# A state-space decoder layer on eight cores: the rounding of the z weights ahead of a batch's exponentials, their low part behind the gate multiplication, and silu ahead of the square

## The chip, the cores and the metric

The program runs on all 8 cores of one Trainium2 chip. Each core computes 8 of 64 sequences (512 of 4096 tokens) with the same instructions and its own copy of the weights; the cores exchange nothing. The metric is the device time in microseconds (us) of the slowest core, as the median of several executions. PE is TensorE, DVE is VectorE, ACT is ScalarE, POOL is GpSimd, SP is SyncE.

## What is computed

One decoder layer in float32, three blocks, each with a residual and a layer norm. The change lies in the first, a selective state-space mixer:

```
xn   = rms(x) * norm_w                                 # 64 sequences x 64 tokens x 256
z, xc, B, C, dt = split(xn @ in_proj_w.T)              # 3072, 3072, 128, 128, 48 columns
xc   = silu(conv_b + causal conv over 4 tokens of xc)
h_t  = exp(A dt_t) h_{t-1} + B_t x_t ;  y_t = C_t h_t + D x_t      # 48 heads of 64, state 128
y    = rms(y) * inner_norm_w * silu(z)
x    = layernorm(x + (x + y @ out_proj_w.T))
```

Cross attention (32 heads of 8 columns) and a gated feed-forward block with dequantised integer weights (256 to 704 to 256) follow.

## The kernel before

The 48 heads are worked in 24 pairs, k = 0 to 23; a pair has 128 of the 3072 channels, and a core's 512 tokens lie along the free axis. There is no planner: each engine has one queue in an order written by hand, and semaphores join the queues. A product in near-float32 precision is made of three matmuls: of each operand there is a rounded part and the rest (its low part). Only ACT rounds (`round_wx`, `round_zh`); the low parts are subtracted on POOL (`rest_wx`) and DVE (`rest_zh`).

PE's queue in iteration k: `gate_in(k)` (z of pair k, six matmuls into one PSUM bank, behind the gate multiplication of pair k-1, since the bank is read there, and behind `rest_zh(k)`), `scan(k)`, `initial(k)` (the initial state's part, with the last third of the z weights), `to_tokens(k+1)` (transposes), `conv_in(k+3)`, two differences of the next batch where there is one, `out_proj(k-1)`, two more differences.

The decay matrices are exponentials of differences of cumulative sums. They are made in batches of four pairs: behind pairs 1, 5, 9, 13 and 17 PE makes four difference products and ACT four exponentials (`decay`, line 795). The exponential's table (`LN_EXP`) and that of silu (`SILU`) are different ones, so ACT loads the one ahead of the exponentials (line 922) and the other behind them (line 894). The third difference waits for the first exponential, whose bank it takes.

ACT's queue in iteration k: behind a batch the last two exponentials and the load of silu's table; then `round_zh(k+1)` (line 789), `square(k-1)` (line 878, for the root mean square), `silu_z(k)` (line 882, in place in PSUM), `round_wx(k+5)`, in some iterations the rounding of feed-forward weights, `tokens(k+1)` (silu, line 872), `conv(k+3)` (line 803); ahead of a batch the table load and the first two exponentials.

DVE's queue in iteration k: `rest_zh(k+1)` (line 1085), ce = initial product times decays (line 1113), y = scan + ce (line 1119), the gate multiplication yz = y times weight times silu(z) (line 1127), in pairs 8, 10, 12 and 14 the low part wl of feed-forward weights (line 1133), in pairs 15, 17 and 20 the dequantising of down weights (line 1103), in pairs 17, 19 and 22 their low part (line 1096), the conv's other three taps for pair k+3 (line 1077) and their edge (line 1081), in pairs 2 to 5 the rotation of the attention keys (lines 1058 and 1061).

POOL's queue in iteration k: `rest_wx(k+5)` (line 1315), the mask and skip term of pair k+2 (gd, line 1331; ahead of it, every fourth pair, dd), its product with the exponentials (e_sb, line 1339), the sum of squares (ssq, line 1398); once each, at pair 21, the doubling of x (line 1413).

SP issues all large loads in order; the z weights have three buffers, and the load for pair k+3 waits for `rest_zh(k)`.

Of the kernel before, what the change touches and what calls it, by code (L numbers as in the profile page):

```python
# [32 lines left out]
PAIRS = HEADS // 2  # L33
# [64 lines left out]
def program(nc, d, out):  # L98
    ctx = ExitStack()
    with ctx:  # L100
# [165 lines left out]
        def batch_after(k):  # L266

            j = k - BATCH_AT
            return range(j + BATCH, j + 2 * BATCH) if j % BATCH == 0 and j + 2 * BATCH <= PAIRS else range(0)
# [508 lines left out]
        def _(act):  # L778
            def round_wx(k):
                act.wait_ge(s[f"wx_in{k % X_RAW}"], 16 * (k // X_RAW + 1))  # L780
                if k >= X_SPLIT:
                    act.wait_ge(s["p_x"], k - X_SPLIT + 1)
                act.activation(wx[:, k % X_SPLIT, 0], wx_raw[:, k % X_RAW], ACT.Copy).then_inc(s["wx_hi"], 1)  # L783

            def round_zh(k):
                act.wait_ge(s[f"zr_in{k % Z_RAW}"], 16 * (k // Z_RAW + 1))
                if k >= 2:
                    act.wait_ge(s["p_init"], k - 1)
                act.activation(zh[:, k % 2, 0], zr_raw[:, k % Z_RAW], ACT.Copy).then_inc(s["zh_hi"], 1)  # L789

            def decay(k):
                act.wait_ge(s["diff"], k + 1)
                if k >= E_RING:
                    act.wait_ge(s["p_in"], k - E_RING + 1)
                act.activation(e_sb[:, k % E_RING].rearrange("p h t s -> p (h t s)"), diff_bank(k), ACT.Exp  # L795
                               ).then_inc(s["decay"], 1)

            def conv(k):

                act.wait_ge(s["p_x"], k + 1)  # L800
                if k >= PRE:
                    act.wait_ge(s["p_xt"], k - PRE + 1)
                act.activation(acc[:, k % PRE], x_bank(k), ACT.Identity, scale=par[:, k, C_W + TAPS - 1:C_W + TAPS],  # L803
                               bias=par[:, k, C_CB:C_CB + 1]).then_inc(s["conv"], 1)
# [62 lines left out]
            def tokens(k):  # L867

                act.wait_ge(s["p_xt"], k + 1)
                if k >= 2:  # L870
                    act.wait_ge(s["p_in"], k - 1)
                act.activation(xt[:, k % 2], b_xt.rearrange("p (t c) -> p t c", c=P), ACT.Silu).then_inc(s["xt"], 1)  # L872

            def square(k):
                act.wait_ge(s["y"], k + 1)
                if k >= 2:
                    act.wait_ge(s["ssq"], k - 1)
                act.activation(sq[:, k % 2], y[:, k % 2], ACT.Square).then_inc(s["sq"], 1)  # L878

            def silu_z(k):  # L880
                act.wait_ge(s["p_z"], k + 1)
                act.activation(b_z, b_z, ACT.Silu).then_inc(s["sz"], 1)  # L882
# [7 lines left out]
            for k in range(PAIRS):  # L890
                if k >= 1 and len(batch_after(k - 1)):
                    for i in batch_after(k - 1)[2:]:
                        decay(i)
                    act.preload_act_table_set(SILU)
                if 2 <= k + 1 < PAIRS:
                    round_zh(k + 1)
                if k >= 1:
                    square(k - 1)
                if k:
                    silu_z(k)  # L900
                if k + W_AHEAD < PAIRS:
                    round_wx(k + W_AHEAD)
                if k in W_AT:

                    kt, u = divmod(W_AT.index(k), 2)
                    act.wait_ge(s["raw_in"], 16 * 2 * KT)
                    act.activation(wh[:, kt, u], raw[:, kt, u], ACT.Copy, bias=-128.0).then_inc(s["w_hi"], 1)
                if k - 1 in WD_AT:
                    i = WD_AT.index(k - 1)
                    act.wait_ge(s["wd"], i + 1)  # L910
                    act.activation(wd_h[:, 2 * i:2 * i + 2], w_d[:, 2 * i:2 * i + 2].bitcast(F32), ACT.Copy
                                   ).then_inc(s["wd_hi"], 1)
                if k + 1 < PAIRS:
                    tokens(k + 1)
                if k + PRE < PAIRS:
                    conv(k + PRE)
                if KEY_TR_AT <= k < KEY_TR_AT + CT:
                    c = k - KEY_TR_AT
                    act.wait_ge(s["k_tr"], c + 1)
                    act.activation(k_t[:, :, c], bank[0].rearrange("p (t k) -> p t k", k=P), ACT.Copy).then_inc(s["k_sb"], 1)  # L920
                if len(batch_after(k)):
                    act.preload_act_table_set(LN_EXP)  # L922
                    for i in batch_after(k)[:2]:
                        decay(i)
# [72 lines left out]
        def _(dve):  # L997
# [67 lines left out]
            def key_rope(t):  # L1065
                dve.wait_ge(s["k_raw"], 2)
                rope(k_raw[:, t], t, krt, kru, "krope_t", "krope_u", trig)
# [15 lines left out]
            def rest_zh(k):  # L1083
                dve.wait_ge(s["zh_hi"], k + 1)
                dve.tensor_tensor(zh[:, k % 2, 1], zr_raw[:, k % Z_RAW], zh[:, k % 2, 0].bitcast(F32),  # L1085
                                  ALU.subtract).then_inc(s["zh_lo"], 1)
# [7 lines left out]
            def rest_down(i):  # L1094
                dve.wait_ge(s["wd_hi"], i + 1)
                dve.tensor_tensor(wd_l[:, 2 * i:2 * i + 2], w_d[:, 2 * i:2 * i + 2].bitcast(F32),
                                  wd_h[:, 2 * i:2 * i + 2].bitcast(F32), ALU.subtract).then_inc(s["wd_lo"], 1)

            def down_weights(i):

                dve.wait_ge(s["fw_in"], 16 * (2 + WD_PIECES))
                for c in (2 * i, 2 * i + 1):
                    ins = dve.scalar_tensor_tensor(w_d[:, c].bitcast(F32), raw_d[:, c], -128.0, sd[:], ALU.add, ALU.mult)
                ins.then_inc(s["wd"], 1)

            for k in range(PAIRS):
                if 2 <= k + 1 < PAIRS:
                    rest_zh(k + 1)
                dve.wait_ge(s["p_init"], k + 1)
                dve.wait_ge(s[f"eb_in{k // 2 % 2}"], 32 * (k // 4 + 1))  # L1110
                if k >= 1:
                    dve.wait_ge(s["y"], k)
                dve.tensor_tensor(ce[:], b_init, eb[:, k // 2 % 2, k % 2], ALU.mult).then_inc(s["ce"], 1)  # L1113
                dve.wait_ge(s["ce"], k + 1)
                if k == 0:
                    dve.wait_ge(s["p_in"], 1)
                if k >= 2:
                    dve.wait_ge(s["sq"], k - 1)
                dve.tensor_tensor(y[:, k % 2].rearrange("p (t b s) -> p t b s", b=2, s=S),  # L1119
                                  y_banks[:, :, 0:TILES * S].rearrange("p b (t s) -> p t b s", s=S),  # L1120
                                  ce[:].rearrange("p (t b s) -> p t b s", b=2, s=S), ALU.add).then_inc(s["y"], 1)

                dve.wait_ge(s["y"], k + 1)
                dve.wait_ge(s["sz"], k + 1)
                if k >= 2:
                    dve.wait_ge(s["p_out"], k - 1)
                dve.scalar_tensor_tensor(yz[:, k % 2], y[:, k % 2], par[:, k, C_IW:C_IW + 1], b_z, ALU.mult,  # L1127
                                         ALU.mult).then_inc(s["gate"], 1)
                if k - 1 in W_AT:

                    kt, u = divmod(W_AT.index(k - 1), 2)
                    dve.wait_ge(s["w_hi"], W_AT.index(k - 1) + 1)
                    dve.scalar_tensor_tensor(wl[:, kt, u], raw[:, kt, u], -128.0, wh[:, kt, u].bitcast(F32), ALU.add,
                                             ALU.subtract).then_inc(s["w_lo"], 1)
                if k in WD_AT:
                    down_weights(WD_AT.index(k))
                if k - 2 in WD_AT:
                    rest_down(WD_AT.index(k - 2))
                if k + PRE < PAIRS:
                    taps(k + PRE)  # L1140
                if k == 0:
                    dve.wait_ge(s["trig_a"], 2)
                    dve.tensor_scalar(trig[:, 2], trig[:, 1], -1.0, None, ALU.mult).then_inc(s["trig_d"], 1)
                    dve.wait_ge(s["trig_d"], 11)
                if KEY_AT <= k < KEY_AT + TILES:
                    key_rope(k - KEY_AT)
# [388 lines left out]
```

## Time and profile before

| what | value |
|---|---|
| median of 3 runs | 305.94 us (305.88 to 306.19) |
| profiled execution | 305.43 us |
| its span on the slowest core (7) | 303.6 us |
| spans of the eight cores | 296.3 to 303.6 us |
| busy, core 7: PE, DVE, ACT, POOL | 266.3, 216.4, 159.3, 166.4 us |

The span runs from the first to the last instruction of a core; the profiled execution's own time is 1.83 us longer than the longest span. Busy time is an average over stages: the pairs of the mixer, on which the change bears, lie between about 34 and 207 us on core 7; attention and feed-forward follow. Where nothing else is said, rows are of core 7.

### The profile page before, as it was taken

The numbers are of one execution on the slowest core, as the hardware profiler recorded it, in microseconds if no ns is written. First come the engines' busy times: TensorE is split into PE (matmuls) and PEld (weight loads), VectorE is DVE, ScalarE is ACT, GpSimd is POOL, SyncE is SP. The second block draws the span as 40 slices with busy tenths as digits, with TensorE's granted clock in tenths as the row PEclk, the third lists the DMA queues.
The fourth block names the chain that finished last, engine by engine and source line by source line (L and its number), as shares of the span: only waits on it lengthen the run. The fifth ranks groups of instructions, "written<-read, shape, count | busy, mean of one in ns | idle before, by whom it ended". The sixth has DMA issues, their size and how long they took to land.

```text
span 303.6 us, 6107 instructions; the slowest of 8 cores (296.3 to 303.6 us)
## 1 busy us (share of the span) xinstructions
PE 266.3 (88%) x2282; PEld 212.8 (70%) x2282; DVE 216.4 (71%) x381; ACT 159.3 (52%) x288; POOL 166.4 (55%) x157
## 2 busy tenths in 40 slices
PE   0898689979899999999989999799689989899991
PEld 0776556856688768868767788588576766899981
DVE  0689375999889959996998899553875466455463
ACT  2466648634874696478447845223344452724430
POOL 0598924877579839974966599354498000000000
PEclk9999669999999999999999999799979867799997
DMA  5932875555538354341515140000000000000011
GB/s 149 205 97 52 148 153 173 170 124 165 145 71 212 110 158 98 95 137 60 153 56 154 27 138 19 1 3 0 2 0 2 2 0 2 0 2 1 2 36 35
DMA packets 21831, 23.97 MB, mean 79 GB/s; under 512 B 6850, under 2 KB 18886, under 8 KB 21802
## 3 DMA queue, kind: packets, MB, share of 16 engines
q1 hardware_dynamic: 20522, 22.29, 28.4%
q10 hardware_dynamic: 1280, 1.30, 1.7%
q8 instruction: 18, 0.29, 0.4%
q14 instruction: 11, 0.09, 0.1%
HBM read 22.75 MB, written 0.82 MB: 78 GB/s over the span
## 4 chain that ended last, share of the span: by engine, by line
PE 54%; DVE 23%; issue 8%; ACT 6%; DMA 6%; SPq 2%; POOL 1%; POOLq 0%; DVEq 0%; ACTq 0%
PE psum L397 25%; PE psum L499 7%; DVE acc L1077 4%; PE psum L476 4%; PE psum L694 3%; PE psum L705 3%; PE psum L718 2%; DMA ident<-k_ident 2%; PE psum L451 2%; DMA eb<-ec_rows 2%; DVE yz L1127 2%; PE psum L681 2%; DVE y L1119 2%; DVE ce L1113 2%; ACT L922 2%
## 5 line engine op out<-in xcount | busy, mean ns | idle before, releaser
L1077 DVE SCALAR_TENSOR_TENSOR acc<-psum,par,acc 128x504 f32<-128x504 f32 (+2 forms) x72 | 52.7, 732 | 4.2 <-ACT acc L803 2.3
L499 PE MATMUL psum<-wo_raw,yz 128*128 128x256 f32 x192 | 45.3, 379 | 0.0
L397 PE MATMUL psum<-xh,zh 128*128 128x512 f32 x96 | 38.4, 441 | 5.5 <-DVE yz L1127 5.5
L1315 POOL TENSOR_TENSOR wx<-wx_raw,wx 128x256 fp32r<-128x256 f32 x24 | 17.8, 747 | 41.2 <-ACT wx L783 41.1
L499 PEld LDWEIGHTS psum<-wo_raw,yz 128*128 128x128 f32 x192 | 36.2, 189 | 5.6
L1311 POOL TENSOR_TENSOR rl<-rl,mhalf 128x1 f32<-128x1 f32 (+2 forms) x7 | 4.7, 676 | 63.9 <-DVE rl L1175 63.9
L1398 POOL TENSOR_TENSOR ssq<-ssq,sq 128x512 f32<-128x512 f32 x23 | 34.3, 1492 | 9.2 <-ACT sq L878 9.2
L397 PE MATMUL psum<-xh,wx 128*128 128x512 f32 x96 | 36.8, 425 | 1.2 <-DVE acc L1081 1.2
L1331 POOL TENSOR_TENSOR gd<-g_sb,dd 128x512 f32<-128x512 f32 x24 | 34.2, 1427 | 0.5
L1339 POOL TENSOR_TENSOR e_sb<-e_sb,gd 128x512 f32<-128x512 f32 x24 | 32.1, 1336 | 2.7 <-ACT e_sb L795 0.9
L882 ACT ACTIVATE psum<-psum 128x512 f32<-128x512 f32 x24 | 14.0, 582 | 29.1 <-PE psum L397 29.1
L803 ACT ACTIVATE acc<-psum,par 128x512 f32<-128x512 f32 x24 | 18.7, 779 | 19.2 <-PE psum L397 19.1
L1113 DVE TENSOR_TENSOR ce<-psum,eb 128x512 f32<-128x512 f32 x24 | 16.4, 685 | 15.9 <-PE psum L397 10.9
L397 PEld LDWEIGHTS psum<-xh,zh 128*128 128x128 f32 x96 | 19.0, 198 | 11.2 <-issue 7.5
L1085 DVE TENSOR_TENSOR zh<-zr_raw,zh 128x384 fp32r<-128x384 f32 x24 | 18.8, 785 | 10.5 <-ACT zh L789 10.5
L872 ACT ACTIVATE xt<-psum 128x512 f32<-128x512 f32 x24 | 14.3, 594 | 16.9 <-PE psum L451 16.8
L476 PEld LDWEIGHTS psum<-e_sb,xt 64*64 64x64 f32 x768 | 14.5, 145 | 12.0 <-issue 8.8
L397 PEld LDWEIGHTS psum<-xh,wx 128*128 128x128 f32 x96 | 18.6, 194 | 5.2 <-issue 1.4
L397 PE MATMUL psum<-ch,zh 128*128 128x512 f32 x48 | 21.4, 445 | 0.0
L1202 DVE TENSOR_REDUCE mx<-psum 128x8 f32<-128x512 f32 x16 | 10.6, 685 | 14.3 <-PE psum L694 14.1
L476 PE MATMUL psum<-e_sb,xt 64*64 64x64 f32 x768 | 18.0, 236 | 2.9 <-ACT xt L872 2.9
L397 PE MATMUL psum<-xl,zh 128*128 128x512 f32 x48 | 19.7, 410 | 0.0
(183 smaller groups left out, 630.6 us busy)
## 6 DMA issues: line engine op xcount, KB each, us to landing
eb<-ec_rows SPq DMA_DIRECT2D x24, 256.0 KB, 4.2
zr_raw<-zr SPq DMA_DIRECT2D x24, 192.0 KB, 3.4
wx_raw<-wx SPq DMA_DIRECT2D x24, 128.0 KB, 3.6
wo_raw<-wo SPq DMA_DIRECT2D x24, 128.0 KB, 2.2
raw_d<-f_wd SPq DMA_DIRECT2D x3, 256.0 KB, 3.3
raw<-f_wg SPq DMA_DIRECT2D x2, 352.0 KB, 3.2
raw<-f_wu SPq DMA_DIRECT2D x2, 352.0 KB, 5.1
out<-xo SPq DMA_DIRECT2D x4, 128.0 KB, 1.8
```

Source lines behind the costliest of these rows:

```text
L397: last = pe.matmul(into, lhs, rhs, start=i == 0, stop=i == len(parts) - 1)
L476: last = pe.matmul(y_banks[h * HP:(h + 1) * HP, b, t * S:(t + 1) * S], xt[r, k % 2, t, h * HP:(h + 1) * HP], e_sb[r, k % E_RING, h, t], st ...
L499: last = pe.matmul(b_o[t // 2][:, t % 2 * D:(t % 2 + 1) * D], yz[:, k % 2, t * P:(t + 1) * P], wo_raw[:, k % O_RAW], start=k == 0 and t % ...
L803: act.activation(acc[:, k % PRE], x_bank(k), ACT.Identity, scale=par[:, k, C_W + TAPS - 1:C_W + TAPS], bias=par[:, k, C_CB:C_CB + 1]).then ...
L872: act.activation(xt[:, k % 2], b_xt.rearrange("p (t c) -> p t c", c=P), ACT.Silu).then_inc(s["xt"], 1)
L1077: dve.scalar_tensor_tensor(a3[:, :, j:S], x3[:, :, 0:S - j], par[:, k, TAPS - 1 - j:TAPS - j], a3[:, :, j:S], ALU.mult, ALU.add).then_inc( ...
L1085: dve.tensor_tensor(zh[:, k % 2, 1], zr_raw[:, k % Z_RAW], zh[:, k % 2, 0].bitcast(F32), ALU.subtract).then_inc(s["zh_lo"], 1)
L1113: dve.tensor_tensor(ce[:], b_init, eb[:, k // 2 % 2, k % 2], ALU.mult).then_inc(s["ce"], 1)
L1315: pool.tensor_tensor(wx[:, k % X_SPLIT, 1], wx_raw[:, k % X_RAW], wx[:, k % X_SPLIT, 0].bitcast(F32), ALU.subtract).then_inc(s["wx_lo"], 1)
L1331: pool.tensor_tensor(gd[:, k % 2], spread(g_sb[:], 1, 2), spread(dd[:, k % BATCH], 2, TILES), ALU.add).then_inc(s["gd"], 1)
L1339: pool.tensor_tensor(e_sb[:, k % E_RING], e_sb[:, k % E_RING], gd[:, k % 2], ALU.mult).then_inc(s["m"], 1)
L1398: pool.tensor_tensor(ssq[:], ssq[:], sq[:, k % 2], ALU.add).then_inc(s["ssq"], 1)
```

## The change

Three steps are moved; no operation, tile or size is added or taken away.

- ACT: `round_zh(k+2)` is issued at the end of iteration k if a batch follows pair k (k = 1, 5, 9, 13, 17), ahead of the load of the exponential's table. The call `round_zh(k+1)` of the following iteration is left out in return. All other iterations keep it where it was.
- ACT: in the iteration behind a batch (2, 6, 10, 14, 18) `silu_z(k)` comes ahead of `square(k-1)`.
- DVE: in every iteration `rest_zh(k+1)` goes from the head, ahead of ce, to the place behind the gate multiplication.

```diff
@@ ScalarE, loop over pairs
-                if 2 <= k + 1 < PAIRS:
+                if 2 <= k + 1 < PAIRS and not len(batch_after(k - 1)):
                     round_zh(k + 1)
-                if k >= 1:
+                if k >= 1 and len(batch_after(k - 1)):
+                    silu_z(k)
                     square(k - 1)
-                if k:
+                elif k:
+                    square(k - 1)
                     silu_z(k)
...
                 if len(batch_after(k)):
+                    round_zh(k + 2)
                     act.preload_act_table_set(LN_EXP)
                     for i in batch_after(k)[:2]:
                         decay(i)
@@ VectorE, loop over pairs
             for k in range(PAIRS):
-                if 2 <= k + 1 < PAIRS:
-                    rest_zh(k + 1)
                 dve.wait_ge(s["p_init"], k + 1)
...
                 dve.scalar_tensor_tensor(yz[:, k % 2], y[:, k % 2], par[:, k, C_IW:C_IW + 1], b_z, ALU.mult,
                                          ALU.mult).then_inc(s["gate"], 1)
+                if 2 <= k + 1 < PAIRS:
+                    rest_zh(k + 1)
                 if k - 1 in W_AT:
```

## Rows read from the trace of the kernel before

**Rows 1.** View of cores: span and mean granted TensorE clock.
```profile
core 0: 298.1 us, clock 0.959
...
core 1: 302.9 us, clock 0.938
...
core 7: 303.6 us, clock 0.937
```

**Rows 2.** Waits of core 7: waiting line, releaser: total us, times, longest.
```profile
DVE zh L1085 <- ACT zh L789: 10.5, 5, 2.9
...
PE psum L397 <- DVE yz L1127: 5.5, 4, 2.0
...
PE psum L397 <- ACT e_sb L795: 2.3, 4, 0.6
```

**Rows 3.** Timeline behind pair 9, ScalarE and PE: start, us, engine, line [idle before].
```profile
105.23 0.78 ACT L803 ACTIVATE acc<-psum,par 128x512 f32<-128x512 f32 x1 [1.01 <-PE psum L397]
...
106.03 1.28 ACT L922 ACT_TABLE_LOAD   x1
...
107.97 0.98 PE L397 MATMUL psum<-dmv,sta 84*128 84x512 f32 x2 [0.58 <-ACT e_sb L795]
...
110.91 0.53 ACT L789 ACTIVATE zh<-zr_raw 128x384 fp32r<-128x384 f32 x1
...
111.34 0.62 ACT L878 ACTIVATE sq<-y 128x512 f32<-128x512 f32 x1
```

**Rows 4.** Timeline of pair 12, three engines.
```profile
121.50 0.58 PE L397 MATMUL psum<-xh,zh 128*128 128x512 f32 x1
...
124.79 0.69 DVE L1113 TENSOR_TENSOR ce<-psum,eb 128x512 f32<-128x512 f32 x1 [0.23 <-PE psum L397]
...
126.24 0.75 DVE L1127 SCALAR_TENSOR_TENSOR yz<-y,par,psum 128x512 f32<-128x512 f32 x1
...
126.48 1.27 POOL L1339 TENSOR_TENSOR e_sb<-e_sb,gd 128x512 f32<-128x512 f32 x1
...
126.90 1.60 DVE L1133 SCALAR_TENSOR_TENSOR wl<-raw,wh 128x704 fp32r<-128x704 int32 x1
...
127.95 0.58 PE L397 MATMUL psum<-xh,zh 128*128 128x512 f32 x1
```

**Rows 5.** Line 1085 by itself: times run, shortest, median, longest in ns.
```profile
L1085 DVE TENSOR_TENSOR zh<-zr_raw,zh x24: 544/552/2302, 25.7 to 193.2; 128x384 fp32r<-128x384 f32 x24
```

**Rows 6.** Timeline of pair 4, three engines.
```profile
68.14 1.34 POOL L1331 TENSOR_TENSOR gd<-g_sb,dd 128x512 f32<-128x512 f32 x1
...
68.25 1.65 DVE L1085 TENSOR_TENSOR zh<-zr_raw,zh 128x384 fp32r<-128x384 f32 x1
...
70.99 1.27 POOL L1398 TENSOR_TENSOR ssq<-ssq,sq 128x512 f32<-128x512 f32 x1
...
71.26 0.75 DVE L1127 SCALAR_TENSOR_TENSOR yz<-y,par,psum 128x512 f32<-128x512 f32 x1
...
72.16 0.47 PE L397 MATMUL psum<-xh,zh 128*128 128x512 f32 x1 [0.69 <-DVE yz L1127]
```

**Rows 7.** Timeline of pairs 21 and 22 on core 7.
```profile
188.84 1.89 POOL L1413 TENSOR_TENSOR r<-xa 128x1024 f32<-128x1024 f32 x1
...
188.85 2.30 DVE L1085 TENSOR_TENSOR zh<-zr_raw,zh 128x384 fp32r<-128x384 f32 x1
...
193.41 0.47 PE L397 MATMUL psum<-xh,zh 128*128 128x512 f32 x1 [2.04 <-DVE yz L1127]
...
199.51 0.75 DVE L1127 SCALAR_TENSOR_TENSOR yz<-y,par,psum 128x512 f32<-128x512 f32 x1
...
200.41 0.47 PE L397 MATMUL psum<-xh,zh 128*128 128x512 f32 x1
```

**Rows 8.** Timeline of core 1, VectorE, pair 21.
```profile
186.90 0.55 DVE L1085 TENSOR_TENSOR zh<-zr_raw,zh 128x384 fp32r<-128x384 f32 x1
```

**Rows 9.** Busy time by stage, core 7; the column behind POOL is the granted clock.
```profile
190.00:201.00 11.00, 8.96 (x67) 6.83 (x66) 6.39 (x9) 3.54 (x7) 3.16 (x3) 0.84 0.01 1
```

## The prediction

> **What bounds the kernel now.** I read the view of cores first. The same instructions take 298.1 us on core 0 at a mean granted clock of 0.959, 302.9 on core 1 at 0.938 and 303.6 on core 7 at 0.937 [rows 1]; core 7 sets the time, and core 1 is 0.7 us behind it, so a change has to be summed for both. The profiled execution took 305.43 us around its span of 303.6; the median of the runs is 305.94, 0.51 more. About 0.2% (0.6 us) is what a measurement can tell from no change.
>
> Then the waits [rows 2]. TensorE (PE) waits for VectorE's gate multiplication 5.5 us in 4 places and for ScalarE's exponentials 2.3 us in 4; VectorE waits 10.5 us in 5 places for ScalarE's rounding of the z weights. That last and largest number is idle time of an engine; whether it matters must be read in one of its places.
>
> Such a place is the batch behind pair 9 [rows 3]. ScalarE ends conv at 105.23 + 0.78 = 106.01 and loads the exponential's table at 106.03, with no gap: this queue is full here. PE stands 0.58 us until the first exponential and starts the second pair of difference products at 107.97. VectorE's long wait follows, ended by the rounding at 110.91. But VectorE's next product (ce) needs PE's initial product anyway, and the gate it leads to has over a microsecond before PE asks for it. So the rounding is late where nobody on the path waits, and is to be moved to a place where PE does.
>
> In a plain iteration, that of pair 12 [rows 4], PE starts the gate's input product at 121.50 and the next at 127.95, 6.45 us later, without idling. VectorE starts ce 3.29 after PE's start and the gate (yz) 4.74 after it; the gate ends at 126.99, and 0.15 later PE could go on (the distance in [rows 6]: 71.26 + 0.75, then 72.16). That leaves 127.95 - 127.14 = 0.8 us of slack. PE bounds; VectorE is close.
>
> **Part 1, rounding ahead of the exponentials.** It moves one activation past a table load, four exponentials and a second load. Its own occupation is 111.34 - 110.91 = 0.43 us [rows 3]. Everything behind it on ScalarE's queue at that place is 0.43 later: load, first exponential, PE's second pair of difference products, and then the whole PE queue, which nothing gives back, because PE bounds the following iterations. Four batches show that PE wait already [rows 2]; the fifth (behind pair 5) is held by VectorE's ce now, and becomes ScalarE's once VectorE is earlier (part 3). 5 x 0.43 = **+2.15**. Bounds: 0 if PE had other work (it stands), 0.53 a batch with the activation's whole length. Its input is there: the transfer is asked for three pairs ahead.
>
> **Part 2, silu before square** in the iteration behind a batch. It brings silu forward by one square. The gate behind it waits for ce and y as well, and has slack there: **0**. If PE had waited for that gate, it would be worth at most the 0.62 of one square [rows 3] five times, 3.1; no wait of PE on silu is in the list.
>
> **Part 3, the low part behind the gate.** The instruction (rest below) reads two tiles in SBUF. Its duration is 544 ns at least, 552 in the median, 2302 at most [rows 5]: what stretches it is read in [rows 6]. It starts at 68.25, while POOL is in an addition from 68.14 to 69.48, and ends at 69.90, 0.42 after POOL's end. So it waits until POOL's instruction is over and then runs. The Trainium skill ("SBUF — State Buffer", section "Who interferes with whom") states the rule: a VectorE instruction with two SBUF inputs and a GpSimd one that reads SBUF exclude each other for the whole instruction, whoever starts second waiting. The trace agrees with it by that 0.42, and it speaks against this change, which puts such an instruction between the gate and PE; without it the pace term below would be 0 and the sum 1.5 smaller.
>
> *Where VectorE bounds (pairs 3 to 5, with the keys' rotation in its queue).* Now rest stands ahead of ce and takes 1.65. Behind the gate of pair 4 it would start 0.66 after the gate's start (the distance of 126.24 and 126.90 in [rows 4]), at 71.92; POOL's sum of squares ends at 72.26, so rest ends at 72.68 and takes 0.76. That saves 0.9 in each of two iterations, **-1.8**. Bounds: -3.3 if three rests ran at 0.55; 0 if POOL's next instruction were in the way again.
>
> *Where PE bounds.* Rest now adds to the path from gate to PE. Unstretched, 0.47 of the slack of 0.8 is used and it costs nothing. But for pair 12 it would start at 126.90, inside POOL's multiplication of 126.48 to 127.75 [rows 4]; it ends 0.42 later, at 128.17, and PE starts at 128.32 instead of 127.95: +0.37. POOL's own queue will run a little earlier, no longer delayed by rest in its old place; I take 0.3. POOL's phase follows from ScalarE's rounding of the x weights behind PE's product, so the pattern repeats: pairs 7, 8, 11, 12 and 19, 5 x 0.3 = **+1.5**. (Right behind a batch, ce starts earlier and PE's slack covers it; pairs 15, 16 and 20 to 22 come next.) Bounds: 0, and 5 x 0.9 (a whole POOL instruction, 1.27 in [rows 6], less the 0.35 of slack that is left) = 4.5.
>
> *Queued behind rest on VectorE*: the low part of the feed-forward weights (wl), the dequantising of the down weights and the taps. Pairs 15 and 20 have dequantising, so there VectorE's queue, started by PE through ce, sets the end, and has one rest more than before: 2 x 0.55. At pair 22 the gate already sets PE's start (199.51 + 0.75, PE at 200.41 [rows 7]): rest adds 0.47. Together **+1.5**. For wl (pairs 8, 10, 12, 14), which itself waits for POOL (1.60 in [rows 4]): if it follows rest without giving way, the taps come 0.1 later than PE can use in two of them, **+0.2**; if POOL gets in between, up to 1.27 in each of four, 5.1.
>
> *Core 7 alone.* At pair 21 rest and a POOL addition started within 0.01 us: on core 7 rest lost and took 2.30 [rows 7], on core 1 it won and took 0.55 [rows 8]. Behind the gate this race is gone: **-1.75**. PE's idle of 2.04 ahead of 193.41 goes too, and the granted clock of 0.84 between 190 and 201 us [rows 9] may return to 1.00, worth at most 11 x 0.16 = 1.8; I take 1.5.
>
> *Transfers.* SP's load of the z weights waits for rest, now some 2.1 us later (124.79 to 126.90 [rows 4]); behind it stand the loads of x weights, exponential rows and out weights. It is asked for three pairs ahead, 3 x 6.45 us, so **0**; without that cover it would be the move itself, 2.1.
>
> **The sum.** Core 1: 2.15 - 1.8 + 1.5 + 1.5 + 0.2 = +3.55, 302.9 to 306.45. Core 7: 3.55 - 1.75 - 1.5 = +0.3, 303.9. The slowest core would be one like core 1: 306.45 - 303.6 = +2.85, that is 308.3 on the profiled time and 308.8 on the median of the runs. I predict **308.5**.
>
> **Rivals.**
> *The port is free behind the gate* (the faster side). Most rests of before did not wait (median 552 ns). Then pace costs 0, VectorE's stretch gives 3.3 and core 1 has 2.15 - 3.3 + 1.5 + 0.2 = +0.55, 303.45; core 7 is below it. The span ends at 303.45, the time at about 305.5 to 305.8, and lower if POOL also lets the dequantising pairs through (-1.1). It decides from where rests behind gates average under 0.6 us. Against it stands POOL's multiplication at just that place [rows 4].
> *wl gives way to POOL.* Up to 5.1, less slack, in place of 0.2: about 310.5. For it: POOL's next instruction is already waiting when rest ends. Against: rest and wl follow each other without a wait between.
> *The clock of the last stretch.* Cores 0 and 1 differ by 4.8 us at clocks 0.959 and 0.938 [rows 1]. If the shift of the mixer's end leaves cores like 1 as well off as core 0, core 7 with +0.3 sets the time: about 306, or 304.5 if its other terms are small.
> *Only the idle moves*, and gains and losses cancel: 305.9.
>
> **How the numbers follow.** The forecast 0.52, wl giving way 0.14, the port free 0.17 (half of it faster, a third no change), the clock 0.10 (most of it faster or no change), cancelling 0.07. Faster 0.18, same 0.13, slower 0.69. The range goes from the port-free case, 305.2, to wl giving way, 310.6; the forecast's own is 307 to 310.
>
> **What would show it.** In the changed profile: PE's wait for the exponentials near 1.0 us in five places instead of 0.58 in four; VectorE's wait for the rounding gone; rest behind the gate at about 1.2 us and PE's starts 6.7 us apart in pairs 7, 8, 11, 12; starts under 7 us apart in pairs 3 to 5; core 7's 2.30 gone. The prediction is wrong if rest stays at 0.55 behind the gate, if PE's wait at a batch does not grow, or if the granted clock behind the mixer changes more than these terms.

## The result, and the profile after

The changed kernel takes 312.7 us (median of 4 runs, 312.24 to 314.51), the kernel before 306.06 in the same comparison: a ratio of 1.0228, 95% interval 1.0186 to 1.0269, 6.6 us slower. The forecast was 308.5 with a range to 310.6: right in sign, outside in size. Ratios here and below compare fast executions alone, so they are not exactly the quotients of the medians beside them.

The profiled execution of the changed kernel took 312.89 us. Its view of cores answers to [rows 1]:

```profile
core 1: 305.1 us, clock 0.954
...
core 5: 311.1 us, clock 0.944
...
core 7: 306.8 us, clock 0.955
```

Core 7, the slowest before, is no longer it; core 5 is. What lies behind the mixer differs from core to core by several microseconds in every run, so the kernels are compared here by the mixer. Core 1 shows why: its mixer grew by 6.9 us and its span only by 2.2, since what follows its last gate product took 107.7 us before and 102.6 after. A *step* k is the distance from PE's first weight load for the gate's input product of pair k to the one of pair k+1, and the median over the eight cores is shown. In plain pairs of the kernel before it is 6.44 to 6.47 us, so a longer one names its own place.

| step | before | after | E1 | E2 | E3 | E4 | E6 | E7 |
|---|---|---|---|---|---|---|---|---|
| 3, 4 (rotation) | 8.49, 7.37 | 7.44, 6.61 | 8.18, 7.36 | 7.83, 6.61 | 7.44, 6.61 | 7.44, 6.61 | 7.44, 6.61 | 7.44, 6.61 |
| 5, 17 (batch) | 8.37, 8.47 | 8.78, 8.90 | 8.78, 8.78 | 8.37, 8.48 | 8.79, 8.87 | 8.78, 8.90 | 8.79, 8.89 | 8.78, 8.78 |
| 7, 19 (plain) | 6.44, 6.44 | 6.45, 6.45 | 6.45, 6.45 | 6.80, 6.78 | 6.45, 6.45 | 6.45, 6.45 | 6.45, 6.45 | 6.45, 6.45 |
| 9, 13 (batch, behind wl) | 8.70, 8.71 | 10.23, 10.23 | 8.88, 8.88 | 9.82, 9.82 | 8.88, 8.88 | 9.01, 9.01 | 8.90, 8.89 | 8.79, 8.78 |
| 11, 15 (behind wl) | 6.44, 6.45 | 7.58, 7.58 | 6.45, 6.45 | 7.99, 7.99 | 6.45, 6.45 | 7.07, 7.06 | 6.45, 6.45 | 6.46, 6.45 |
| 16 (behind dequantising) | 7.92 | 7.79 | 7.44 | 7.80 | 6.75 | 7.80 | 7.92 | 6.72 |
| 20, 21 (dequantising) | 6.45, 6.35 | 7.21, 7.65 | 6.45, 7.71 | 7.30, 7.65 | 6.45, 6.04 | 7.22, 7.64 | 7.22, 7.64 | 7.00, 7.44 |
| 22 | 5.52 | 5.94 | 5.51 | 5.94 | 5.54 | 5.93 | 5.94 | 5.93 |
| pair 2 to pair 23 | 148.1 | 154.3 | 149.3 | 154.6 | 145.3 | 150.75 | 149.3 | 147.6 |

Added up, the steps' medians give 147.3 us before and 154.2 after; the last row is larger for the kernel before because single cores lose time there in other places (147.2 to 150.6 by core). Of the 6.9 us by which the steps of the changed kernel exceed those of before (with step 8, 6.45 to 6.59), 5.3 lie in 9, 11, 13 and 15, the iterations that follow those with the low part of the feed-forward weights (wl) on VectorE; their batches account for 0.3 of it. Steps 20 and 21 have 2.1 more, 3 and 4 have 1.8 less.

The waits of core 5 after, as in [rows 2]:

```profile
DVE ce L1114 <- PE psum L397: 24.2, 12, 3.6
...
PE psum L397 <- ACT e_sb L795: 5.0, 5, 1.0
...
PE psum L397 <- DVE acc L1084: 4.7, 6, 1.2
...
PE psum L397 <- DVE zh L1088: 2.5, 5, 1.7
```

VectorE's wait for the rounding (10.5 us) is gone, and turned into one for PE: ce now waits 24.2 us for the initial product. PE's wait for the exponentials doubled to 5.0 us, five times up to 1.0. PE waits 4.7 us for the conv's edge addition (acc, line 1084), six times, where core 7 of the kernel before had one such wait of 1.2 (in step 16); and 2.5 for the low part of the z weights, 1.7 of it in step 3, where only cores 3 and 5 have it.

Where those 4.7 come from, in iteration 8 and the beginning of 9 of the changed kernel, core 5 (start, duration, engine, line):

```profile
98.20 0.75 DVE L1128 SCALAR_TENSOR_TENSOR yz<-y,par,psum 128x512 f32<-128x512 f32 x1
...
98.86 0.55 DVE L1088 TENSOR_TENSOR zh<-zr_raw,zh 128x384 fp32r<-128x384 f32 x1
...
99.07 1.49 POOL L1342 TENSOR_TENSOR e_sb<-e_sb,gd 128x512 f32<-128x512 f32 x1
...
99.33 1.98 DVE L1136 SCALAR_TENSOR_TENSOR wl<-raw,wh 128x704 fp32r<-128x704 int32 x1
...
101.23 2.26 DVE L1080 SCALAR_TENSOR_TENSOR acc<-psum,par,acc 128x504 f32<-128x504 f32 x3
...
103.36 1.26 POOL L1334 TENSOR_TENSOR gd<-g_sb,dd 128x512 f32<-128x512 f32 x1
...
103.52 1.14 DVE L1084 TENSOR_TENSOR acc<-acc,par 128x24 f32<-128x24 f32 x1
...
104.81 0.47 PE L397 MATMUL psum<-xh,wx 128*128 128x512 f32 x1 [1.22 <-DVE acc L1084]
...
109.63 0.99 PE L397 MATMUL psum<-dmv,sta 84*128 84x512 f32 x2 [1.00 <-ACT e_sb L795]
```

The gate starts at 98.20, and rest (line 1088) at 98.86: it takes its shortest 0.55. So far the change is free. But POOL's e_sb has been issued at 99.07, while rest ran (it takes 1.49 instead of 1.27), and wl, issued at 99.33, ends 0.75 after e_sb's end: 1.98 us. The taps start at 101.23, and their edge, which has two SBUF operands itself, meets another POOL instruction (gd, 103.36) and takes 1.14. PE stands 1.22 us for it at 104.81. The exponentials' wait of 1.00 at 109.63 answers to the 0.58 of [rows 3].

That form, with rest let through, is the one of pairs 10 and 14 on all cores. In pair 12 on all cores, and in pair 8 on all but core 5, rest itself waits first, and VectorE then meets two POOL instructions (core 0, pair 8):

```profile
94.90 1.28 POOL L1342 TENSOR_TENSOR e_sb<-e_sb,gd 128x512 f32<-128x512 f32 x1
...
95.48 1.11 DVE L1088 TENSOR_TENSOR zh<-zr_raw,zh 128x384 fp32r<-128x384 f32 x1
...
96.13 1.61 POOL L1401 TENSOR_TENSOR ssq<-ssq,sq 128x512 f32<-128x512 f32 x1
...
96.51 1.98 DVE L1136 SCALAR_TENSOR_TENSOR wl<-raw,wh 128x704 fp32r<-128x704 int32 x1
```

In the kernel before, wl stood directly behind the gate and already waited for one POOL instruction in every place ([rows 4]: e_sb ends at 127.75, wl at 128.50, again 0.75 later). What the change adds is rest ahead of it. From the gate's start to wl's end the medians over the cores were 1.9 us in pair 8, 2.3 in pair 12 and 1.95 in pairs 10 and 14; they are now 3.7, 3.7 and 3.1. All four wl are alike, and rest has a longer median than in [rows 5]; the first line is from core 7 before, the others from core 5 after:

```profile
L1133 DVE SCALAR_TENSOR_TENSOR wl<-raw,wh x4: 1222/1291/1599, 99.5 to 142.1; 128x704 fp32r<-128x704 int32 x4
...
L1136 DVE SCALAR_TENSOR_TENSOR wl<-raw,wh x4: 1967/1975/1979, 99.3 to 146.9; 128x704 fp32r<-128x704 int32 x4
...
L1088 DVE TENSOR_TENSOR zh<-zr_raw,zh x24: 545/832/1654, 25.5 to 204.9; 128x384 fp32r<-128x384 f32 x24
```

Three iterations after pair 8, in pair 11, PE waits for rest itself: the late wl has made taps, ce and gate late, POOL is in e_sb when rest wants to start, and rest takes 1.65.

```profile
122.55 1.27 POOL L1342 TENSOR_TENSOR e_sb<-e_sb,gd 128x512 f32<-128x512 f32 x1
...
122.58 1.65 DVE L1088 TENSOR_TENSOR zh<-zr_raw,zh 128x384 fp32r<-128x384 f32 x1
...
124.29 0.50 PE L397 MATMUL psum<-xh,zh 128*128 128x512 f32 x1 [0.24 <-DVE zh L1088]
```

And at pair 20 the dequantising behind rest takes 2.92 for its two instructions, where it took 2.07 on core 0 of the kernel before; the taps for the last pair end late, so PE waits 1.32 for them ahead of the keys' transposes. The later starts of the gate's product wait for rest as foreseen from [rows 7]:

```profile
190.79 0.84 DVE L1088 TENSOR_TENSOR zh<-zr_raw,zh 128x384 fp32r<-128x384 f32 x1
...
191.30 1.48 POOL L1342 TENSOR_TENSOR e_sb<-e_sb,gd 128x512 f32<-128x512 f32 x1
...
191.56 2.92 DVE L1106 SCALAR_TENSOR_TENSOR raw_d<-raw_d,sd 128x256 f32<-128x256 int32 x2
...
194.41 2.26 DVE L1080 SCALAR_TENSOR_TENSOR acc<-psum,par,acc 128x504 f32<-128x504 f32 x3
...
196.94 0.66 PE L568 MATMUL psum<-ident,krt 128*128 128x128 f32 x4 [1.32 <-DVE acc L1084]
...
199.53 0.50 PE L397 MATMUL psum<-xh,zh 128*128 128x512 f32 x1 [0.21 <-DVE zh L1088]
...
205.47 0.50 PE L397 MATMUL psum<-xh,zh 128*128 128x512 f32 x1 [0.16 <-DVE zh L1088]
```

### The profile page after: what moved, and what is told of

It is laid out like the page before. It is cut to its first block, busy times and chain, and to the rows that moved or that the text cites. A ratio compares the mean times of both kernels' runs of the same rounds, so it can differ in the third digit from the quotient of the medians.

```text
span 311.1 us, 6107 instructions; the slowest of 8 cores (305.1 to 311.1 us)
## 1 busy us (share of the span) xinstructions
PE 267.6 (86%) x2282; PEld 212.7 (68%) x2282; DVE 218.8 (70%) x381; ACT 159.9 (51%) x288; POOL 165.8 (53%) x157
## 4 chain that ended last, share of the span: by engine, by line
PE 46%; DVE 31%; issue 7%; ACT 6%; DMA 5%; SPq 2%; POOL 1%; POOLq 0%; DVEq 0%; ACTq 0%
PE psum L397 22%; DVE acc L1080 6%; PE psum L499 4%; PE psum L694 4%; PE psum L476 3%; DVE zh L1088 3%; DVE y L1120 3%; DVE ce L1114 3%; PE psum L718 3%; DVE yz L1128 3%; PE psum L705 2%; DVE wl L1136 2%; ACT L925 2%; DMA ident<-k_ident 2%; PE psum L681 2%
## 5 line engine op out<-in xcount | busy, mean ns | idle before, releaser
L397 PE MATMUL psum<-xh,zh 128*128 128x512 f32 x96 | 37.3, 429 | 4.5 <-DVE zh L1088 2.5
L1114 DVE TENSOR_TENSOR ce<-psum,eb 128x512 f32<-128x512 f32 x24 | 16.5, 686 | 31.8 <-PE psum L397 24.2
L1401 POOL TENSOR_TENSOR ssq<-ssq,sq 128x512 f32<-128x512 f32 x23 | 33.0, 1434 | 8.8 <-ACT sq L878 8.8
L1334 POOL TENSOR_TENSOR gd<-g_sb,dd 128x512 f32<-128x512 f32 x24 | 33.3, 1386 | 0.5
L397 PEld LDWEIGHTS psum<-xh,zh 128*128 128x128 f32 x96 | 18.3, 191 | 10.9 <-DVE zh L1088 5.0
L949 ACT ACTIVATE pr<-pr 128x512 f32<-128x512 f32 x16 | 10.0, 630 | 20.3 <-DVE pr L1200 20.3
L1088 DVE TENSOR_TENSOR zh<-zr_raw,zh 128x384 fp32r<-128x384 f32 x24 | 19.9, 831 | 0.0
```

Of the source, the lines that this page charges most:

```text
L397: last = pe.matmul(into, lhs, rhs, start=i == 0, stop=i == len(parts) - 1)
L1334: pool.tensor_tensor(gd[:, k % 2], spread(g_sb[:], 1, 2), spread(dd[:, k % BATCH], 2, TILES), ALU.add).then_inc(s["gd"], 1)
L1401: pool.tensor_tensor(ssq[:], ssq[:], sq[:, k % 2], ALU.add).then_inc(s["ssq"], 1)
```

## The experiments

In what was written ahead of them, theory A is that weight work behind rest gives way to POOL, B that rest itself slows every gate, C that ScalarE's moves are the cost.

### E1: ScalarE's moves alone

```diff
 # against the changed kernel, VectorE
+                if 2 <= k + 1 < PAIRS:
+                    rest_zh(k + 1)
                 dve.wait_ge(s["p_init"], k + 1)
...
-                if 2 <= k + 1 < PAIRS:
-                    rest_zh(k + 1)
```

> Only the two moves on ScalarE (rounding ahead of the exponentials' table, silu ahead of square); the low part stays at the head of VectorE's iteration. All theories: each batch shifts TensorE's second difference products by 0.43 us, four or five times, and nothing gives it back, so +1.7 to +2.2 us over before: 307.8 to 308.3. Theory A (the weight work behind the low part gives way to GpSimd, which costs most of the 6.6 us) says no more than that. Theory C (ScalarE's move is the main cost) says 310 or more. TensorE's wait for the exponentials is to grow from 0.58 to 1.0 us.

Measured: 306.48 us against 304.43 on that chip, ratio 1.0089 (1.0053 to 1.0125). Steps 5 and 17 are 0.41 and 0.31 longer, 9 and 13 only 0.18 each, and step 21 is 1.36 longer. That last is not the race of [rows 7] and [rows 8]: rest wins it here on all eight cores (0.55), where three lost it before. It is the dequantising of pair 20, whose two instructions take 2.99 us; PE waits 1.36 for the edge behind them (core 0):

```profile
183.03 2.99 DVE L1106 SCALAR_TENSOR_TENSOR raw_d<-raw_d,sd 128x256 f32<-128x256 int32 x2
...
188.99 0.55 DVE L1088 TENSOR_TENSOR zh<-zr_raw,zh 128x384 fp32r<-128x384 f32 x1
...
189.12 0.66 PE L568 MATMUL psum<-ident,krt 128*128 128x128 f32 x4 [1.36 <-DVE acc L1084]
```

Rest stands at the head here, so ScalarE's moves alone, which shift POOL's queue, can bring the dequantising into POOL's way. C falls as the main cause: the time grew by 0.9% of 2.3%, and the steps by 1.6 us of 6.9.

### E2: VectorE's move alone

The kernel before, with `rest_zh(k + 1)` behind the gate as in the diff of the change; ScalarE untouched.

> Only the low part behind the gate; ScalarE's order as before. Theory A (weight work gives way): the six pairs with long steps stay, and the five batches at 0.43 go: 312.7 - 2.1 = 310.5. Theory B (the low part itself delays every gate product by its wait): the same sum of 310.5, but the extra time is spread evenly, TensorE's starts 6.7 us apart in pairs 7, 8, 11, 12 and 19. Theory C: 306 to 307.

Measured: 310.21 us, ratio 1.0178 (1.0112 to 1.0243), the expected size. Steps 7 and 19 do show B's pattern (6.80 and 6.78), but 9, 11, 13 and 15 hold 1.1 to 1.55 each. In the changed kernel, where ScalarE's order is another, 7 and 19 are 6.45. The mixer as a whole is as long as there (154.6 against 154.3): what ScalarE's moves cost at the batches they give back in 3, 7, 11, 15 and 19, so the two parts' losses do not add up.

### E3: the low part at the head where weight work follows

```diff
+            work = [k - 1 in W_AT or k in WD_AT or k - 2 in WD_AT for k in range(PAIRS)]
             for k in range(PAIRS):
+                if 2 <= k + 1 < PAIRS and work[k]:
+                    rest_zh(k + 1)
                 dve.wait_ge(s["p_init"], k + 1)
...
-                if 2 <= k + 1 < PAIRS:
+                if 2 <= k + 1 < PAIRS and not work[k]:
                     rest_zh(k + 1)
```

> The changed kernel, but in the nine pairs in which feed-forward weights are worked on VectorE (8, 10, 12, 14, 15, 17, 19, 20, 22) the low part is back at the head. Theory A: the wait of that work for a whole GpSimd instruction goes, and with it the long steps of pairs 9, 11, 13, 15 and 20 and 21: 312.7 - 5 to 6 = 306.7 to 307.7, the rest being ScalarE's batches (+2.1) less the gain of the rotation pairs (-1.8). Theory B: only a part of the pairs is relieved, 310 to 311.

Measured: 300.7 us against 304.43, ratio 0.9867 (0.9799 to 0.9936): faster than both kernels, and further than A expected. Steps 9, 11, 13, 15, 20 and 21 are cured but for the batches' 0.18; step 16 falls to 6.75, 1.2 below the kernel before, which was not foreseen: PE's wait of 1.2 for the edge there is gone. What is left, on the slowest core:

```profile
DVE ce L1117 <- PE psum L397: 24.0, 16, 3.8
...
PE psum L397 <- ACT e_sb L795: 5.0, 5, 1.0
...
PE psum L397 <- DVE acc L1084: 1.2, 1, 1.2
```

### E4: wl with one SBUF operand

```diff
-                    dve.scalar_tensor_tensor(wl[:, kt, u], raw[:, kt, u], -128.0, wh[:, kt, u].bitcast(F32), ALU.add,
-                                             ALU.subtract).then_inc(s["w_lo"], 1)
+                    dve.wait_ge(s["conv"], k + PRE + 1)
+                    dve.scalar_tensor_tensor(wl[:, kt, u].rearrange("p (a b) -> p a b", a=2),
+                                             raw[:, kt, u].rearrange("p (a b) -> p a b", a=2), -128.0,
+                                             spread(x_bank(k + PRE)[:, 0:HID // 2], 1, 2), ALU.add,
+                                             ALU.subtract).then_inc(s["w_lo"], 1)
```

> The changed kernel; in pairs 8, 10, 12 and 14 the instruction for the low part of the feed-forward weights has the same size and place but takes its second operand from the conv's PSUM bank instead of SBUF, so that it has one SBUF operand; the layer's output is then another one, because these low parts are wrong. Theory A, by way of the port: it no longer waits for GpSimd, 0.80 us instead of 1.97, the long steps of pairs 9, 11, 13 and 15 shrink by about 0.8 to 1.1 each: 312.7 - 3.5 = 309.2. If it is not the port (a slow instruction, or a queue effect of VectorE): still 1.9 to 2.0 us each and 312.7.

Measured: 306.52 us, ratio 1.0026 (0.999 to 1.0062) to before. The same instruction with 704 elements in the same place takes 0.88 instead of 1.97 us (line 1137: times run, shortest, median, longest):

```profile
L1137 DVE SCALAR_TENSOR_TENSOR wl<-raw,psum x4: 874/880/889, 96.5 to 140.7; 128x704 fp32r<-128x704 int32 x4
```

It runs inside a POOL instruction that started at 96.12 and is not held up by it (slowest core, pair 8):

```profile
95.47 1.11 DVE L1088 TENSOR_TENSOR zh<-zr_raw,zh 128x384 fp32r<-128x384 f32 x1
...
96.12 1.62 POOL L1404 TENSOR_TENSOR ssq<-ssq,sq 128x512 f32<-128x512 f32 x1
...
96.50 0.87 DVE L1137 SCALAR_TENSOR_TENSOR wl<-raw,psum 128x704 fp32r<-128x704 int32 x1
```

Rest still waits for POOL here (1.11), wl does not. Steps 9 and 13 shrink by 1.22, 11 and 15 by 0.52, 3.5 together, the figure expected. So it is the second SBUF operand that makes wl wait, not its length or its place. About 1.5 of the 5.0 us is left, 1.2 of it in steps 11 and 15, where rest still meets e_sb and takes 1.58 and PE waits for rest: this part is rest's own wait, theory B in two pairs.

### E6: the low part at the head in the four pairs with wl alone

E3 with `work = [k - 1 in W_AT for k in range(PAIRS)]`.

> The changed kernel, with the low part back at the head in the four pairs 8, 10, 12 and 14 alone. Theory A: the long steps of pairs 9, 11, 13 and 15 (10.24, 7.58, 10.23, 7.58 us) go back to 8.9, 6.45, 8.9 and 6.45, together 5.0 us less: 154.3 - 5.0 = 149.3 us between the gate products of pairs 2 and 23, a ratio of 1.005 to 1.01; pairs 16, 20, 21 stay at 7.8, 7.2 and 7.65, as the dequantising there still follows the low part. If the low part at the head also mends those, they come to 6.5 as well and it is 146.

Measured: 305.3 us against 305.63 there, ratio 1.001 (0.9983 to 1.0037); the mixer is at 149.3, to the tenth. Rest ahead of wl in four iterations accounts for 5.0 us of the change's loss; 16, 20, 21 and 22 stay long.

### E7: all weight work behind the taps

The blocks of wl, dequantising and wd_l move from ahead of `taps(k + PRE)` to behind it; everything else is the changed kernel.

> The changed kernel, with all weight work on VectorE (low parts and dequantising) behind the conv's taps instead of ahead of them. Theory A, in the form that the work is late for the taps and these for the conv product two iterations on: the taps no longer wait for a GpSimd instruction, so that the conv product is never late; the work delays ce of the next pair instead, by up to 0.8 us, of which 0.3 to 0.5 reach TensorE: 150 to 152 us between the gate products of pairs 2 and 23, a ratio of 1.01. If the wait only moves to ce at full length: 154, as in the changed kernel.

Measured: 303.16 us against 305.63, ratio 0.9941 (0.991 to 0.9972), better than expected: with this, the change as a whole gains 0.6%. The median mixer is only 0.5 us shorter than before; its slowest core takes 148.7 instead of 150.6. Timeline of pair 10:

```profile
109.82 2.28 DVE L1080 SCALAR_TENSOR_TENSOR acc<-psum,par,acc 128x504 f32<-128x504 f32 x3
...
112.13 0.27 DVE L1084 TENSOR_TENSOR acc<-acc,par 128x24 f32<-128x24 f32 x1
...
112.33 0.88 DVE L1138 SCALAR_TENSOR_TENSOR wl<-raw,wh 128x704 fp32r<-128x704 int32 x1
...
112.33 2.03 POOL L1401 TENSOR_TENSOR ssq<-ssq,sq 128x512 f32<-128x512 f32 x1
...
113.64 0.69 DVE L1114 TENSOR_TENSOR ce<-psum,eb 128x512 f32<-128x512 f32 x1 [0.43 <-PE psum L397]
```

wl comes directly behind the edge and runs at once; POOL's ssq, issued in the same 0.01 us, is the one that waits (2.03). Then ce follows, which has one SBUF operand, and it waits only for PE. The wait did not move to ce, as I had thought. On two of the eight cores POOL went first in pair 10: wl took 2.04 there, and their step 11 is 7.71 instead of 6.45.

### E5, E8, E9, E10, E11: other combinations

E5 is E3 with ScalarE's order of before; E8 the kernel before with rest behind the gate in pairs 2 to 5 alone; E9 is E8 with the weight work behind the taps; E10 the kernel before with only the weight work moved so; E11 is E9 with ScalarE's order of the change.

> As the run in which the low part stands at the head in the nine pairs with weight work and behind the gate in the others, but with ScalarE's order of before (no rounding ahead of the exponentials, square ahead of silu). All theories: the batches lose 0.41, 0.18, 0.17 and 0.4 us again (what the run of ScalarE's moves alone showed), so 1.2 us less between the gate products of pairs 2 and 23 than there: 145.3 - 1.2 = 144.1 us, a ratio of about 0.983 to before. If silu ahead of square and the early rounding are what lets the low part behind the gate work, it is slower than that run instead, 146 or more between those products.

> The kernel before, with the low part behind the gate in pairs 2 to 5 alone, where the keys' rotation fills VectorE's queue. All theories that accept the measured gain there: pairs 3 and 4 take 7.4 to 7.8 and 6.6 us instead of 8.49 and 7.37, nothing else moves: 1.4 to 1.8 us less, 146.3 to 146.7 between the gate products of pairs 2 and 23 where before has 147.3 to 150.6, ratio 0.99 to 0.995. If the gain there belongs to ScalarE's early rounding, nothing: 147.3 or more.

> The version that the measurements point to: the low part behind the gate in pairs 2 to 5 alone, the weight work on VectorE behind the taps, ScalarE's order of before. Theory A: the gain of the rotation pairs stays (1.5), the conv product of pair 16 is no longer late (another 1.2), pairs 9 and 13 are 0.2 shorter, and no batch is lengthened: 147.3 - 3.1 = 144.2 us between the gate products of pairs 2 and 23, a ratio of 0.98 to 0.985. If the gains are the same time counted twice: 145.8, as with the rotation pairs alone.

> The kernel before with nothing moved but the weight work, behind the taps. Theory A: only pairs 9, 13 and 16 get shorter, by 0.2, 0.2 and 1.2 us: 145.7 us between the gate products of pairs 2 and 23, ratio 0.99 to 0.995. If the wait turns up at ce instead: 147.3 as before.

> As the run with the rotation pairs and the work behind the taps, but with ScalarE's order of the change (rounding ahead of the exponentials, silu ahead of square). If rounding there costs 0.41 us a batch whatever stands around it: 144.2 + 1.6 to 2.0 = 146 us between the gate products of pairs 2 and 23. If part of it is given back, as the 0.17 us of pairs 9 and 13 in the run of ScalarE's moves suggests: 145 to 145.4.

| run | us, before there | ratio (interval) | pair 2 to 23 | expected |
|---|---|---|---|---|
| E5 | 301.36, 305.63 | 0.9897 (0.9852 to 0.9942) | 146.05 | 144.1 |
| E8 | 303.52, 305.63 | 0.9924 (0.9889 to 0.9959) | 145.9 | 146.3 to 146.7 |
| E9 | 304.1, 305.83 | 0.9989 (0.9951 to 1.0027) | 148.3 | 144.2 |
| E10 | 305.34, 305.83 | 1.003 (0.998 to 1.008) | 149.8 | 145.7 |
| E11 | 306.21, 305.83 | 1.0066 (1.0035 to 1.0097) | 149.5 | 145 to 146 |

E8 has steps of 7.83 and 6.61 in the rotation pairs: 1.4 of the 1.8 us gained there is VectorE's move. The other 0.4, in step 3, comes with ScalarE's moves (8.18 in E1, 7.44 in the changed kernel). Three of E8's cores took 147.7 to 152.2 us from pair 2 to pair 23; the median does not follow them. E5 loses 0.4 less at each batch than E3, but has 7.83, 6.80, 7.91 and 6.64 in steps 3, 7, 16 and 21 instead of 7.44, 6.45, 6.75 and 6.04: ScalarE's moves cost PE at the batch and shift POOL's queue so that later instructions of VectorE meet it less (the first dequantising of pair 15 takes 1.23 to 1.28 in E5, 0.80 to 0.83 in E3). How much of this is rounding and how much silu was not separated. E9, E10 and E11 missed: steps 11 and 15 are 6.92 (7.14 in E11), 21 and 22 7.9 and 6.9. There rest stands at the head of the iteration, so edge, wl and rest follow each other. Pair 10 of E9, slowest core:

```profile
113.90 0.52 DVE L1081 TENSOR_TENSOR acc<-acc,par 128x24 f32<-128x24 f32 x1
...
114.34 2.04 POOL L1400 TENSOR_TENSOR ssq<-ssq,sq 128x512 f32<-128x512 f32 x1
...
114.35 0.88 DVE L1137 SCALAR_TENSOR_TENSOR wl<-raw,wh 128x704 fp32r<-128x704 int32 x1
...
115.15 1.64 DVE L1085 TENSOR_TENSOR zh<-zr_raw,zh 128x384 fp32r<-128x384 f32 x1
...
116.71 0.68 DVE L1113 TENSOR_TENSOR ce<-psum,eb 128x512 f32<-128x512 f32 x1
```

The edge waits for e_sb (0.52), wl behind it runs at once, and rest then waits for the whole of ssq, 1.64; ce is late. In E7 edge and wl follow each other too, but rest stands elsewhere, and steps 11 and 15 lose nothing where wl runs at once.

## Why the prediction was wrong, step by step

**Rounding ahead of the exponentials**: right in kind, too large. PE's wait grew from 0.58 to 1.0 in five places. Steps 5 and 17 pay 0.41 and 0.43, as worked out (0.43). Steps 9 and 13 pay 0.18 in E1; there the conv product had been late by about 0.2 before (8.47 in E10, where the weight work is out of its way). Together 1.2 for these four, and up to 0.7 at pair 1, where the cores scatter, against 2.15 in the sum. What the prediction left out is that these moves also shift POOL's queue, which E1 and E2 show to cost or give back as much in other pairs.

**Silu before square**: 0 was taken; no wait of PE on silu appears. It wasn't tried alone.

**VectorE's rotation pairs**: -1.8 was forecast, -1.05 and -0.75 came. E8 has 1.4 of it without the rest of the change; that the sum fits to the tenth is partly luck, as 0.4 of it belongs to ScalarE's moves.

**The pace where PE bounds**: +1.5 was forecast, +0.2 came (step 8: 0.14; 7, 12 and 19: 0.03 or less). Rest does wait behind the gate (0.90, 1.11, 1.65 and 1.11 us in pairs 7, 8, 11 and 12 on core 0), so the rival in which the port is free falls; E2's 6.80 and 6.78 show that PE can pay for it. In the changed kernel gate and POOL come earlier than in [rows 4], and in pair 7 rest ends just ahead of PE's need; in pair 11 PE does wait for it, but behind a late wl.

**Weight work behind rest: the step that failed.** The prediction put it as "if it follows rest without giving way, the taps come 0.1 later than PE can use in two of them, +0.2". wl does give way, every time: it took 1.96 to 1.98 us in all four iterations on all cores, ended 1.2 to 1.8 us later behind its gate than before (medians over the cores), and steps 9, 11, 13 and 15 lost 1.35, 1.13, 1.35 and 1.13 more than with ScalarE's moves alone, together 5.0 (E6: 5.0). Of these, 3.5 are wl's own wait for POOL (E4) and 1.5 are left when it has none. The rival in which wl gives way was priced up to 5.1, the right size, but had a chance of 0.14 and was then cut by an assumed slack. The argument against it, that no wait stands between rest and wl, was the mistake: wl is issued only when rest is nearly through, and POOL, whose queue is full here, has issued its next instruction 0.26 to 0.39 us earlier. The Trainium skill ("SBUF — State Buffer", section "Who interferes with whom") says that whoever issues first has the port pair which VectorE and GpSimd share for its whole instruction. The trace agrees: wl takes 1.98 us behind a POOL instruction issued 0.26 us ahead of it (99.07 and 99.33). On core 1 the mixer lost 3.4 us more than the 3.55 of the sum: 4.8 from this term and 0.9 from dequantising and pair 22, less 1.0 for the rounding and 1.3 for the pace, which were put too high.

**Dequantising**: the 2 x 0.55 was mis-sized. Pair 15 cost nothing (step 16 is 0.12 shorter). Steps 20 and 21 cost 2.1: 0.8 in step 20, and 1.3 in step 21 by the same kind of wait, 2.92 us for pair 20's two instructions. E3 cures both, but E1, which has rest at the head in pair 20 too, loses 1.36 in step 21: there POOL's phase decides, and not rest's place alone. **Pair 22**: +0.47 was forecast, +0.42 came.

**Core 7 alone**: from pair 2 to pair 23 it went from 150.6 to 154.4 us, where core 1, which had won its race, went from 147.3 to 154.2: 3.1 less of a loss, where 1.75 + 1.5 was forecast. The race of pair 21 is gone, and the granted clock between 190 and 201 us, 0.84 in [rows 9], is 1.00 on this core. That one core no longer stood out made no difference, because all others came up to it.

**The clock of the last stretch**, a rival: the mean granted clock of cores 1 and 7 rose from 0.938 and 0.937 to 0.954 and 0.955, and after the last gate product the slowest core took 105.6 us instead of 107.7. It hid a part of the loss on some cores and did not cause it.

## What to carry to other kernels

Where VectorE and POOL both have full queues, as here, count which instructions of VectorE have two SBUF operands, and in what sequence they stand: of two in a row the second can wait for a whole POOL instruction (wl behind rest: 1.97 us instead of 0.88), even if the first ran unhindered. A moved instruction is then to be judged by its new neighbours as much as by its own wait. Set such instructions apart by ones with a PSUM operand: placing the low part by what follows it turned 2.3% slower into 1.3% faster (E3).

## What the runs showed of the hardware that was not expected

Which of two neighbours goes through depends on which was issued first, down to a tenth of a microsecond. Behind rest, POOL's next instruction had been issued 0.26 to 0.39 us ahead of wl in all 64 places of the changed kernel and E2, and wl took 1.96 to 1.98 in each. Behind the edge it can go either way. In E7 and E9, pairs 10 and 14, POOL's instruction was issued within 0.02 us of wl: wl ran at once in 29 of 32 places (0.88, with POOL's stretched to 2.03) and lost in three (2.03 to 2.04). In E11 POOL's came 0.08 to 0.10 ahead in ten places, and wl took 1.98 in all ten, although the edge took only 0.18 (core 0, pair 10's wl):

```profile
113.03 0.18 DVE L1084 TENSOR_TENSOR acc<-acc,par 128x24 f32<-128x24 f32 x1
...
113.05 1.31 POOL L1404 TENSOR_TENSOR ssq<-ssq,sq 128x512 f32<-128x512 f32 x1
...
113.13 1.98 DVE L1141 SCALAR_TENSOR_TENSOR wl<-raw,wh 128x704 fp32r<-128x704 int32 x1
```

A waiting instruction ends a fixed time after POOL's: wl 0.75 us, rest 0.41 (122.58 + 1.65 against 122.55 + 1.27), the edge 0.04 (103.52 + 1.14 against 103.36 + 1.26).

The time behind the mixer varies: with the same instructions a core took from 102.7 to 107.7 us from its last gate product to its end in the kernel before, so the slowest of eight cores can hide a microsecond or two of a real change.
